# A fused eight-sample transformer block: another row spacing in the DRAM scratch of q and k, and another place for the row-max matmuls

**Profiler page.** How to read it: one execution, slowest core, us unless ns; L and a number is a source line. 1 busy time by engine, 2 the same in 40 slices (tenths; PEclk the granted TensorE clock), 3 DMA queues, 4 the chain that set the end, 5 groups by cost and what they waited for, 6 DMA issues and landing times.

```text
span 338.6 us, 6716 instructions
## 1 busy us (share of the span) xinstructions
PE 307.7 (91%) x2644; PEld 237.7 (70%) x2644; DVE 209.3 (62%) x418; ACT 207.2 (61%) x416; POOL 105.9 (31%) x98
## 2 busy tenths in 40 slices
PE   0499888997899999999999999999999999999996
PEld 0132226886678857769868878977977977967995
DVE  0022225875599786786786787686787777721753
ACT  0232114556375794659768777777886886886661
POOL 4000054653253290380431332233233143143220
PEclk9979999999799999999999999999999999999999
DMA  6999999949999406926526515516606501001010
GB/s 245 426 421 421 421 388 409 415 131 145 367 150 292 169 7 117 282 67 96 64 75 101 77 64 100 90 61 101 94 27 132 95 8 57 2 5 62 1 33 31
DMA packets 18624, 52.89 MB, mean 156 GB/s; under 512 B 2961, under 2 KB 5649, under 8 KB 15137
## 3 DMA queue, kind: packets, MB, share of 16 engines
q1 hardware_dynamic: 18592, 52.47, 54.2%
HBM read 41.82 MB, written 10.50 MB: 155 GB/s over the span
## 4 chain that ended last, share of the span: by engine, by line
PE 69%; DMA 13%; ACT 6%; DVE 6%; issue 2%; SPq 2%; POOL 1%; ACTq 0%; DVEq 0%; POOLq 0%
PE PS L951 34%; PE PS L1151 9%; PE PS L1133 7%; DMA ring<-wdelta_in 6%; PE PS L1109 5%; PE PS L1253 4%; DMA k_stack<-qk_scr 3%; DMA base<-base_in 2%; DMA qk_scr<-qk_parts 2%; PE PS L982 2%; ACT h2T_hi L489 2%; PE PS L1161 2%; SPq L262 1%; PE PS L975 1%; PE PS L989 1%
## 5 line engine op out<-in xcount | busy, mean ns | idle before, releaser
L777 DVE TENSOR_REDUCE negmax<-PS 128x2 f32<-128x512 f32 x128 | 82.4, 686 | 18.9 <-PE PS L1109 16.3
L646 ACT ACTIVATE probs<-PS 128x512 f32<-128x512 f32 x128 | 69.5, 598 | 29.4 <-PE PS L1133 28.6
L367 POOL TENSOR_TENSOR rs<-ve,neghalf 128x2 f32<-128x2 f32 x16 | 13.8, 863 | 90.8 <-DVE ve L712 90.3
L951 PE MATMUL PS<-wf_hi,g_hi 128*128 128x256 f32 x128 | 38.8, 303 | 0.0
L951 PE MATMUL PS<-h2T_hi,wf_hi 128*128 128x256 f32 x124 | 38.1, 308 | 0.0
L1253 PE MATMUL PS<-ring,hbd 128*32 128x512 f32 x128 | 26.5, 698 | 11.9 <-DMA base<-base_in 11.4
L951 PE MATMUL PS<-wf_lo,g_hi 128*128 128x256 f32 x128 | 36.2, 283 | 0.0
L951 PE MATMUL PS<-wf_hi,g_lo 128*128 128x256 f32 x128 | 36.1, 282 | 0.0
L951 PE MATMUL PS<-h2T_lo,wf_hi 128*128 128x256 f32 x124 | 34.9, 282 | 0.0
L951 PE MATMUL PS<-h2T_hi,wf_lo 128*128 128x256 f32 x124 | 34.9, 281 | 0.0
L1151 PE MATMUL PS<-probs,v_all 128*32 128x256 f32 x512 | 34.3, 385 | 0.2 <-ACT probs L646 0.2
(11 more groups left out here) (139 smaller groups left out, 667.1 us busy)
## 6 DMA issues: line engine op xcount, KB each, us to landing
ring<-wdelta_in SPq DMA_DIRECT2D x15, 1024.0 KB, 17.4
qk_scr<-qk_parts SPq DMA_DIRECT2D x7, 1024.0 KB, 7.4
q_stack<-qk_scr SPq DMA_DIRECT2D x48, 128.0 KB, 4.8
k_stack<-qk_scr SPq DMA_DIRECT2D x48, 128.0 KB, 5.1
wf_f<-wf_in SPq DMA_DIRECT2D x2, 1024.0 KB, 14.8
a<-a_scr SPq DMA_DIRECT2D x8, 256.0 KB, 3.2
out<-X SPq DMA_DIRECT2D x7, 256.0 KB, 2.5
ring<-wdelta_in SPq DMA_DIRECT2D x2, 512.0 KB, 19.6
```

The costliest lines, as they stand in the source:

```text
L367: pool.tensor_tensor(rs[:, :], ve[:, :], neghalf[:, :], ALU.pow).then_inc(rs_ready, 1)
L646: act.activation(probs[s % 2][:, j].rearrange("p t q -> p (t q)"), bank(S_BANKS[n % 3]), ACT.Exp, scale=DH ** -0.5).then_inc(exp_done, 1)
L777: dve.tensor_reduce(negmax[:, :, r * NE * G + e * G + g], bank2(banks[n % len(banks)]), AX.X, ALU.max, negate=True).then_inc(sm_read, 1)
L951: m = pe.matmul(out_, lhs[a], rhs[c], start=first and i == 0 and a == c == 0, stop=last and i == n - 1 and a == 1, **kw)
```

**Old kernel.**

- median of 3 runs: 339.92 us (339.49 to 340.74)
- the profiled execution's own time: 340.44 us
- its span on the core: 338.6 us
- TensorE matmul busy: 307.7 us, 91%
- VectorE busy: 209.3 us, 62%
- ScalarE busy: 207.2 us, 61%
- TensorE share of the chain that ended last: 69%
- DMA share of that chain: 13%

**Computes.**

```python
x = x + relu(x @ Wd_b.T + bd) @ Wu_b.T + bu           # Wd_b, Wu_b = W + 0.1 * (h @ Wdelta.T + bdelta)
h = layernorm(x) * g1 + b1
q, k, v = split(h @ W_qkv.T + b_qkv)                  # 16 heads of 16
scores = einsum('bhqd,bhkd->bhqk', q, k) / 4
o = einsum('bhqk,bhkd->bhqd', softmax(scores), v) @ W_o.T + b_o
x = x + o * a1
h = layernorm(x) * g2 + b2
x = x + (gelu_tanh(h @ W_f1.T + b_f1) @ W_f2.T + b_f2) * a2
```

**Change tried.** Two things change. In the DRAM scratch each (e, r, d) row of 8 KB now has room for five parts of 2 KB and uses four, so rows begin 10 KB apart. And in periods i = 2 to 6 the max pair of heads n, n + 1 stands right behind the score pair of n, n + 1 (the lag is 0, not 4), so that none is left for the end of the period. There the first six heads' maxima alternate between two PSUM banks and the later ones go round three; the wait for ScalarE's and VectorE's reading of the h2 transposes moves from the second max pair to the fourth. VectorE writes `h2T_f` behind the fourth row maximum instead of ahead of the first, and scales the MLP's result behind the tenth instead of the sixth. The MLP's first-layer banks shift by one so that their waits fit. Periods 0, 1 and 7 keep their order, but for the bank numbers (period 7 has no max pairs).

```diff
+SLOTS = 5
 LAG = 4
-        qk_scr = nc.dram_tensor("qk_scr", (B, NE, RT, DH, 2, 2, G * P), FP32).ap()
+        qk_scr = nc.dram_tensor("qk_scr", (B, NE, RT, DH, SLOTS, G * P), FP32).ap()
...
         def f1_bank(c, m):
-            return (S_BANKS[1] if c == B - 1 else ACC) if m == 0 else M_BANKS[m % 3]
+            if m == 0:
+                return S_BANKS[1] if c == B - 1 else ACC
+            return M_BANKS[m % 3 if c == 0 else m - 1]
+
+        def lag(i):
+            return LAG if i < 2 else 0
+
+        def max_bank(b, n):
+            if b == 0:
+                return M_BANKS[n % 2]
+            if lag(b - 1):
+                return M_BANKS[n % 3]
+            return M_BANKS[n % 2 if n < 6 else (n + 2) % 3]
...
-                sp.dma_start(qk_scr[b].rearrange("e r d w h n -> (e r d) (w h n)"),
+                sp.dma_start(qk_scr[b, :, :, :, 0:4].rearrange("e r d s n -> (e r d) (s n)"),
...
-                                     qk_scr[b, :, r, :, w, part].rearrange("e d n -> d e n")).then_inc(stacked[b % 2], 16)
+                                     qk_scr[b, :, r, :, 2 * w + part].rearrange("e d n -> d e n")).then_inc(stacked[b % 2], 16)
...
-                dve.tensor_reduce(negmax[:, :, r * NE * G + e * G + g], bank2(banks[n % len(banks)]),
+                dve.tensor_reduce(negmax[:, :, r * NE * G + e * G + g], bank2(max_bank(b, n)),
...
             for i in range(B):
                 c = i - 1
-                if i >= 1:
+                if i == 1 or i == B - 1:
                     h2T_whole(i - 1)
                 for n in range(NH):
+                    if lag(i) == 0 and i < B - 1 and n == 4:
+                        h2T_whole(i - 1)
                     if i + 1 < B:
                         row_max(i + 1, n)
                     if i == 0 and n == 3:
                         k_low(B - 2, ACC)
-                    if n == 5 and i >= 2:
+                    if n == 9 - lag(i) and i >= 2:
                         mlp_scaled(i - 2)
...
-            def max_pair(b, n, banks=M_BANKS):
+            def max_pair(b, n):
                 if n == 0:
                     pe.wait_ge(stacked[b % 2], 16 * 12 * (b // 2 + 1))
                     if b >= 3:
                         pe.wait_ge(gelu_done, 4 * (b - 2))
-                if n >= len(banks) - 1:
-                    pe.wait_ge(sm_read, NH * b + n + RT - len(banks))
+                if b == 0 or (not lag(b - 1) and n < 6):
+                    if n >= 2:
+                        pe.wait_ge(sm_read, NH * b + n)
+                elif n >= 2:
+                    pe.wait_ge(sm_read, NH * b + n - 1)
...
-                if n == 2 and b >= 2:
+                if b >= 2 and n == (2 if lag(b - 1) else 6):
                     pe.wait_ge(h2T_hi, b - 1)
                     pe.wait_ge(h2T_f_ready, b - 1)
...
-                    if n >= LAG and more:
-                        max_pair(i + 1, n - LAG)
+                    if n >= lag(i) and more:
+                        max_pair(i + 1, n - lag(i))
...
-                if more:
+                if lag(i):
                     max_pair(i + 1, NH - LAG)
                 values(i, SET - 1, 0)
                 values(i, SET - 1, 1)
-                if more:
+                if lag(i):
                     max_pair(i + 1, NH - LAG + 2)
```

More of the change, by code:

```diff
@@ L772, in h2T_whole, with row_max @@
                 whole_of(h2T_f, banks, a, M_G2, M_B2, a + 3).then_inc(h2T_f_ready, 1)
-            def row_max(b, n, banks=M_BANKS):
+            def row_max(b, n):
                 g, e, r = place(n)
                 dve.wait_ge(sm_done, 8 * b + n // 2 + 1)
-                dve.tensor_reduce(negmax[:, :, r * NE * G + e * G + g], bank2(banks[n % len(banks)]),
+                dve.tensor_reduce(negmax[:, :, r * NE * G + e * G + g], bank2(max_bank(b, n)),
                                   AX.X, ALU.max, negate=True).then_inc(sm_read, 1)
@@ L868, in early_max @@
                     n = EARLY_MAX[b][place_]
-                    row_max(0, n, M_BANKS[:2])
-                    row_max(0, n + 1, M_BANKS[:2])
+                    row_max(0, n)
+                    row_max(0, n + 1)
             for b in range(FRONTS):
@@ L995, in early_max @@
                 if place_ in EARLY_MAX.get(b, ()):
-                    max_pair(0, EARLY_MAX[b][place_], M_BANKS[:2])
+                    max_pair(0, EARLY_MAX[b][place_])
             def h1_transpose(b):
@@ L1108, in max_pair @@
                         row = r * ROWS
-                        m = pe.matmul(PS[:, banks[(n + r) % len(banks)], t * P:(t + 1) * P],
+                        m = pe.matmul(PS[:, max_bank(b, n + r), t * P:(t + 1) * P],
                                       q_stack[b % 2][row:row + MROW, e, g, t * 128:(t + 1) * 128],
```

**After the run.** Change in run time: +3.0%.

The changed kernel takes 351.44 us (median of five runs, 349.17 to 355.84) against 339.92 before; the ratio is 1.0304 (95% interval 1.0261 to 1.0347), about 10 us slower. The ratio compares the fast runs alone (349.17, 349.64 and 351.44 us here); the runs of 354.93 and 355.84 us count as slow. The profiled execution is the one of 354.93 us: TensorE's clock was halved in one stretch each of three of its changed periods.

What follows compares the result with a forecast made beforehand. TensorE was taken to set the time in the third to seventh periods; net +0.85 us each, +4.2 us in five, less 0.6 for the spacing: 339.9 + 4.2 - 0.6 = 343.5 us, range 340.8 to 346.0.

Steps and rivals of the forecast that it cites:

- TensorE sets the time in these periods: Third to seventh periods: TensorE is busy 26.06 of the 26.3 us of one period and sets the time.
- the wait for k_stack lies inside the stall of the second max pair: Head of a period: k's rows land about when the first max pair wants them; that wait lies inside the 1.2 us stall.
- the term on the max pairs that had stood alone: Late in the period: two max pairs that stood alone are given back, 0.43 us each.
- VectorE's row maxima behind the normalise hold up the second max pair: Head of a period: first maxima follow VectorE's normalise and are read at about 219.45, so the second max pair stalls about 1.2 us.
- the fourth score pair moves by 1.7 us: Head of a period: behind the stall, the fourth score pair moves from 221.12 to about 222.8, +1.7.
- the row spacing saves 0.6 us: First max pair of all, which waited 3.1 us for k_stack: the scratch spacing helps once, counted as 0.6 us.
- The rival, that the spacing removes all of this wait: Start and periods: spacing removes all 3.1 us, gaps absorb the stall, 0.86 us wins in five periods: 332.5 us; faster 0.08.
- The other half of that rival: Five periods: gaps that follow in the period absorb the stall, so the saved 0.86 us wins in each, 4.3 us.

**Why the direction was right and the size wrong.**

**The measured outcome.** The change makes the kernel about 10 us slower (351.44 us against 339.92; ratio 1.0304, 1.0261 to 1.0347). The main cause is the new place of the max pairs: in the five periods from the third to the seventh, TensorE comes to each max pair two pairs earlier: to the first before the k rows that it reads have landed, and to the second before VectorE has read the first out of the same two PSUM banks. With those two causes taken away (k_stack loaded ahead of the negated maxima, and the first four row maxima over 32 of 256 columns), and all else as changed, the kernel took 339.69 us; with only k_stack loaded ahead it took 344.97 us.

**That TensorE sets the time in these periods, and any new wait in it shows in full: right before the change, and no longer after.** Before, it was busy for 26.06 of 26.3 us. After, the period is a loop of waits: 15.46 us from the first max pair to the end of the products with v, and 12.97 us from there over ScalarE's table load and gelu, the copy of the transposed maxima, SyncE's issues and the landing of k_stack to the next first max pair, 28.43 us in all.

**That the wait for k_stack lies inside the stall of the second max pair and costs nothing: wrong, and this is the step that failed.** The forecast had the k rows land about when the first max pair wants them. The trace of the kernel before already had them later. There the six reads of a period look like this (first and last start, then the time from issue to landing):

```profile
L262 SPq DMA_DIRECT2D k_stack<-qk_scr x6: 425/426/438, 210.4 to 212.8; - x6
DMA to landing us min/median/max: 3.1/4.4/5.4
```

The last one, issued at 212.8 us, landed at about 218.2, while a max pair right behind that period's first scores would have been wanted at about 216.7. And the first max pair stands ahead of the second in TensorE's order and feeds the same row maxima. After the change it was issued 1.82 us after the period's first scores (220.41 to 222.23), and TensorE stood for k_stack for 1.3 to 1.5 us in each of the five periods; only then could VectorE begin, 0.51 us after it was free, and the second max pair came 3.71 us after the first scores, not 3.2. A wait that comes ahead of another one in the same order is hidden by it only if the later one's own end doesn't depend on it. Loading k_stack ahead took the period from 28.43 to 27.63 us and about 5 us off the kernel (ratio 1.0152 instead of 1.0304). The forecast's period was 27.15 us, 1.28 less than measured: 0.80 of that is this wait, and most of the rest is the term on the max pairs that had stood alone, below.

**That VectorE's row maxima behind the normalise hold up the second max pair: right.** With k_stack loaded ahead, that pair was issued 3.11 us after the first scores, after 1.02 us of waiting for VectorE, where 1.2 had been forecast. Short maxima then took the period from 27.63 to 26.73 us, 0.9 us in each of five periods, and the kernel from 344.97 to 339.69 us. While the DMA wait stood, the same short maxima gave back only 0.47 us of a period (27.96 us; the kernel took 349.67 us, ratio 1.030). So each cause hides part of the other: taken away one by one they give back 0.80 and 0.47 us of a period, together 1.70.

**That the fourth score pair moves by 1.7 us: too small.** It moved by 2.37 (4.91 to 7.28 us after the first scores). Of the difference of 0.7 us, 0.5 is the late landing of k_stack (second max pair at 3.71 us, not 3.2); the rest lies behind that pair, from which it takes 3.57 us to the fourth score pair where the forecast's figures leave 3.4.

**That 0.86 us of every period is given back by the two max pairs that had stood alone: wrong by half.** From the fourth score pair to the end of the products it is 10.00 us instead of 10.37 (221.12 to 231.49 before, 227.69 to 237.69 after), and from there to the next period's scores 10.97 (237.69 to 248.66) instead of 11.01 (231.49 to 242.50), though 0.43 us of matmuls were taken out of it. The pair had stood in time in which TensorE would have waited for ScalarE: without it, TensorE waits 0.5 us in each period for the copy of the transposed maxima. With the last of the two put back there, the period stayed at 28.43 us. The sum of a period is then +2.37 - 0.37 - 0.04, about +2.0 us, and 2.1 by the loop, where 0.85 had been forecast; five periods make about 10.6 us and not 4.2.

**That the row spacing saves 0.6 us: right in sign, too small.** Alone it took the kernel from 339.38 to 337.57 us (ratio 0.994, 0.992 to 0.996), because the first k_stack read lands earlier: TensorE waited 1.1 us for it and not 3.1. The rival, that the spacing removes all of this wait, was half true: 0.9 to 2.1 of the 3.1 us stayed in the kernels that had it. In the trace of the kernel before the clock also stood at half from 86 to 89 us, right behind the wait of 3.1 us, and with the spacing alone it did not; but the runs of both kernels at a mean clock of 1.00 still lie about 1.4 us apart (339.0 and 337.6 us in the mean), so most of the gain is the shorter wait. The other half of that rival, that the gaps of a period absorb the stall, is refuted by the period of 28.4 us.

**The clock, which the forecast left out.** In the trace of the changed kernel TensorE's granted clock fell to half, 1.2 GHz, behind a wait for k_stack. Columns: stretch, length, busy time of PE, PEld, DVE, ACT and POOL, granted clock, DMA share, GB/s; the last two lines are whole periods.

```profile
277.00:279.00 2.00, 0.58 (x6) 0.30 (x4) 1.33 (x4) 1.09 (x2) 1.07 (x1) 1.00 0.21 25
279.00:280.00 1.00, 0.98 (x8) 0.85 (x9) 0.44 (x1) 0.00 (x0) 0.99 (x1) 1.00 0.00 0
280.00:281.00 1.00, 0.99 (x10) 0.61 (x8) 0.85 (x2) 0.06 (x1) 0.29 (x1) 0.84 0.00 0
281.00:288.00 7.00, 7.00 (x40) 5.77 (x44) 3.67 (x6) 3.49 (x7) 1.28 (x1) 0.50 0.01 2
...
248.66:277.08 28.42, 26.21 (x255) 21.26 (x254) 19.68 (x38) 20.18 (x39) 7.63 (x7) 1.00 0.45 76
277.08:309.61 32.53, 30.57 (x256) 24.35 (x256) 19.77 (x38) 20.18 (x39) 7.63 (x7) 0.84 0.06 19
```

From 277 to 279 us it was busy for 0.58 us and waited 1.43 us for k_stack; from about 281 to 290 us the clock stood at 0.50, and the period took 32.53 us and not 28.4. The other two falls made periods of 29.79 and 29.50 us. So a fall cost from 1.1 to 4.1 us, and the three together about 6.3. That settles this execution: its five periods took 148.5 us instead of 131.5, its start was 2.5 us shorter, and 17.0 - 2.5 is the 14.5 us between 354.93 us and the 340.44 of the profiled execution before. With the spacing (-1.8) and five periods at full clock (+10.6) the sum is 348.7 us; the runs took 349.17, 349.64, 351.44, 354.93 and 355.84, so that from nearly nothing to some 7 us is left for the clock. For the runs without a trace this split is worked out and not shown. What agrees with it is the mean granted clock of the runs: 0.99 to 1.00 in the two kernels without such waits (337.57 and 339.69 us), 0.985 to 1.00 in the kernel before, 0.965 to 0.989 in the changed kernel, and 0.94 to 0.97 in one with waits of 1.8 and 1.3 us in a period (369.55 us). The Trainium skill, page "TensorE: Matmul & The Clock Gate", section "HAM oscillation — how this bites in real kernels", describes this for a loop that waits for a DMA in every tile: the clock gate halves the clock, and the work behind the wait runs slowly. The trace agrees for three of the five waits, with a clock of 0.50 behind the one of 1.43 us; behind two others, of 1.31 and 1.49 us, the clock stayed at 1.00.

**What stays open.** The order with both causes away is still 0.43 us a period slower than the old one (26.73 against 26.30) and 2.1 us in all (339.69 against 337.57). By the trace, two more max pairs stand ahead of the h2 transposes, for which ScalarE's h2T waits, and the fourth score pair goes 5.74 us after the first and not 4.91. That is 0.83 us, less about 0.4 given back by the max pairs that no longer stand alone; this was only read, not tried. A third bank at the head, which might let the second pair go without a wait, wasn't tried either.

**What to carry to other kernels.**

When work is moved forward in an engine's order, list what each moved instruction reads and when that lands, and price the waits in that order. The landing of a transfer can be read in the trace before the change: last issue plus its time to land. A wait ahead of a second one is hidden only if the second doesn't start from it. A group of matmuls that stands alone is worth its time only if nothing else would fill its place: look at what the engine would wait for there. And if two waits take turns at one spot, moving one shows little; take away the cause of one, then of both.

**What was not expected of the hardware.**

With rows 10 KB apart instead of 8 KB, the same 2 KB pieces landed faster. With the spacing alone, the slowest of a period's six k_stack transfers took 5.1 to 5.3 us in the five periods from 155 us on and the median 4.2 to 4.4; in the kernel before it was 5.4 to 5.9 and 4.4 to 4.9. At the start the median was 5.2 instead of 6.3. The Trainium skill, page "DMA: Bandwidth & Descriptors", section "Latency and other measured facts", tells of a loss of rate at large power-of-two row pitches (164 GB/s at 2 MiB where 512 KiB gives 207) that a padding of a few KiB cures; this case shows a smaller effect of the same sign at 8 KB. Why is not shown here.

TensorE's clock halved behind waits of only 1.2 to 1.8 us, in some periods and not in others of the same kernel. In the changed kernel the five waits for k_stack took 1.51, 1.29, 1.31, 1.49 and 1.43 us, and the clock fell behind the first, the second and the fifth, so the length of the wait alone does not tell. The shortest wait in these periods with such a fall behind it took 1.16 us, for VectorE's maxima, in the kernel with k_stack loaded ahead and the second max pair behind the transposes.
